# Thin attention of a four-layer decoder: value products in 32-column array tiles, four heads side by side

### Which function is being tuned?

```python
x = x + L0_attn(ln(x))        # 16 heads of 8, causal, alibi, softmax
x = x + L0_xattn(ln(x), ctx)  # 16 heads of 8, 77 keys, squared relu, masked, divided by its sum
x = x + L1_attn(ln(x))        # 16 heads of 8, all 512 keys, softmax, output scaled by a small network
x = x + L2_attn(ln(x))        # 16 heads of 8 twice: causal (g), and a window of 32 keys (l)
x = x + L3_xattn(ctx, ln(x))  # 16 heads of 8, 77 keys, softmax

def head(q, k, v, mask):      # every thin head; all in float32
    probs = softmax(q @ k.T * scale + mask)      # 512 x keys
    return probs @ v                             # 512 x 8
```

### Which lines change?

Each thin head gets 32 columns of v instead of 128 (8 values, 8 ones, 8 zeros, and so on, by `thin_heads`), and its product writes 32 partitions of PSUM. The four heads of a quad have the four column groups of TensorE, one behind the other in the program. Two quads with the ones and values in different halves of a strip share a bank. The plan of a thin sublayer is a new one (`plan_quads`): pairs of heads, with the odd pair of a quad half a head's tiles behind, twelve probability buffers (eight of them lie in what v no longer needs), more scores ahead of the first exponential, and fewer constant matmuls among them. At the end the two banks are copied to SBUF, and products with 0/1 matrices bring sums and values to the same partitions for the division. The rows of the output weights are put in the same order on the host. The new matrices are one more load at the start, and the clearing of v at the start is of 2,080 columns instead of 8,192.

```diff
@@ class Core
+    def thin_heads(self, t, g, offset, rows=128):
+
+        at = (CTX_V if t == 4 else t * THIN_V) + g * 256 + offset
+        v = self.v[0:rows, at:at + 2 * 136].rearrange("p (b r) -> p b r", r=136)[:, :, 0:128]
+        return v.rearrange("p b (i c) -> p b i c", c=32)[:, :, :, 0:8]
@@ class Attention
-            self.units = [tuple(range(h, h + 4)) for h in range(0, heads, 4)] if relu else \
-                [(0,), (1,)] + [(h, h + 1) for h in range(2, heads, 2)]
+            self.units = [(h, h + 1) for h in range(0, heads, 2)]
...
     def v_cols(self, pos, tile):
-        at = (4 if tile == "ctx" and not self.wide else len(self.key_tiles) - 1 if tile == "ctx" else tile) \
-            * self.vw + pos * 128
+        if not self.wide:
+            at = (CTX_V if tile == "ctx" else tile * THIN_V) + pos * 32
+            return slice(at, at + 32)
+        at = (len(self.key_tiles) - 1 if tile == "ctx" else tile) * self.vw + pos * 128
         return slice(at, at + 128)
...
+    def plan_quads(self):
+
+        tiles, pairs = self.step_tiles, len(self.units)
+        skew = len(tiles) // 2
+        slots = []
+        for at in range(pairs // 2 * len(tiles) + skew):
+            slot = []
+            for odd in range(2):
+                q, i = divmod(at - odd * skew, len(tiles))
+                if 0 <= q < pairs // 2:
+                    slot += [(p, tiles[i]) for p in self.units[2 * q + odd]]
+            slots.append(slot)
...
+        per_unit = 2 * len(self.score_steps)
+        total = self.heads * len(tiles)
+        lead = per_unit * 3 // 2 if skew else per_unit * 3
...
+        for slot in slots:
+            for i, (p, t) in enumerate(slot):
+                while not self.relu and guards <= self.unit_of[p]:
+                    score(done + 1)
+                    guard()
+                ev.append(("expo", p, t))
+                if self.relu:
+                    project(count)
+                count += 1
+                score(lead + count * len(scores) // total)
+                if i == 1:
+                    while waiting:
+                        ev.append(waiting.pop(0))
+            for q in {p // 4 for p, t in slot if p % 4 == 3}:
+                t = [t for p, t in slot if p == 4 * q + 3][0]
+                waiting.append(("value", q, t))
+                if t == tiles[-1] and q % 2:
+                    waiting.append(("lift", q // 2))
...
+    def probs_free(self, e, n):
+
+        if self.wide and n >= 4:
+            e.wait_ge(self.sub.s["valued"], n - 3)
+        elif not self.wide and n >= 12:
+            e.wait_ge(self.sub.s["valued"], max(self.used[x] for x in self.order[:n - 11]))
...
+    def value_quad(self, e, step):
+
+        co, s = self.sub.core, self.sub.s
+        _, q, tiles, _ = step
+        numbers = [self.order.index((pos, tiles)) for pos in range(4 * q, 4 * q + 4)]
+        opens = tiles == self.step_tiles[0] and q % 2 == 0
+        closes = tiles == self.step_tiles[-1] and q % 2 == 1
+        e.wait_ge(s["probs"], max(numbers) + 1)
+        for t, place in zip(tiles, self.places(tiles)):
+            first, m, _ = self.expo_queries(t)
+            for i, n in enumerate(numbers):
+                last = e.matmul(co.ps[STRIP * i:STRIP * i + STRIP, VALUE_BANK + q // 2, first:first + m],
+                                co.v[:, self.v_cols(4 * q + i, t)], self.probs(n)[:, place],
+                                start=opens and t == tiles[0], stop=closes and t == tiles[-1],
+                                skip_group_check=True)
+        last.then_inc(s["valued"], 1)
+
+    def move_tensor(self, e, i):
...
+        for name, out in zip(("sums", "values"), self.moved(i)):
+            for g in range(2):
+                at = (2 + g) * N + i * 128
+                last = e.matmul(out, co.move(f"{name}_{g}"), co.o[:, at:at + 128], start=g == 0, stop=g == 1,
+                                skip_group_check=True)
+            if i == 0 or name == "values":
+                last.then_inc(s["moved"], 1)
...
+    def divide_thin(self, e, link, i):
...
+        link(e.reciprocal(sums, moved))
...
+            ins = e.tensor_tensor(out, values, sums, ALU.mult)
+        ins.then_inc(s["finished"], 1)
```

More of the change, by code:

```diff
@@ L42 @@
 GROUPED = [4 * s + c for c in range(4) for s in range(4)]
+QUADED = [8 * g + 4 * b + i for i in range(4) for g in range(2) for b in range(2)]
 class Pack:
@@ L129, in by_head, with by_quad, moves @@
     return w.reshape(w.shape[0], -1, 8)[:, order, :].reshape(w.shape[0], -1)
+def by_quad(w):
+    return np.asarray(w).reshape(16, 8, -1)[QUADED].reshape(128, -1)
+def moves():
+    p = Pack()
+    strip, half = np.arange(128) // 32 * 32, np.arange(128) % 16
+    for name, source in (("sums", strip + 16 + half), ("values", strip + half)):
+        for g in range(2):
+            m = np.zeros((128, 128), np.float32)
+            to = np.arange(128)[np.arange(128) % 32 // 16 == g]
+            m[source[to], to] = 1
+            p.add(f"{name}_{g}", m)
+    return p
 def swap_pairs(w):
@@ L371, in packs @@
     return out
+THIN_V, CTX_V, MORE_P = 16 * 32, 8 * 1024, 4096
 BIG_V, BIG_O = 5 * 16 * 128 + 128, 8 * N
@@ L502, in value_sums, with move @@
             for g in range(2):
-                at = t * 2048 + g * 1024
-                ones = self.v[:, at:at + 8 * 136].rearrange("p (h r) -> p h r", r=136)
-                last = e.memset(ones[:, :, 64:72] if g == 0 else ones[:, :, 0:8], 1.0)
-        return last
+                last = e.memset(self.thin_heads(t, g, 16), 1.0)
+        return last
+    def thin_heads(self, t, g, offset, rows=128):
+        at = (CTX_V if t == 4 else t * THIN_V) + g * 256 + offset
+        v = self.v[0:rows, at:at + 2 * 136].rearrange("p (b r) -> p b r", r=136)[:, :, 0:128]
+        return v.rearrange("p b (i c) -> p b i c", c=32)[:, :, :, 0:8]
+    def move(self, name):
+        at, wide, _ = self.moves_at[name]
+        return self.moves[:, at:at + wide]
     def load_table(self, e, function, cell):
@@ L746, in bank, with score, project, guard @@
         return self.sub.core.ps[:, OUT_BANK if job in self.late else self.ring(job) % 6, :]
+    def plan_quads(self):
[9 more added lines that the diff above has]
+            slots.append(slot)
+        scores = [] if self.relu else [(p, t) for p in range(self.heads) for t in self.score_steps]
+        per_unit = 2 * len(self.score_steps)
+        total = self.heads * len(tiles)
+        lead = per_unit * 3 // 2 if skew else per_unit * 3
+        late = [(4 * c - 4 if self.relu else (4 * c - (2, 1)[side == "k"]) * per_unit // 2, (kind, side, c))
+                for kind, side, c in self.late]
+        ev, done, guards, count, waiting = [], 0, 0, 0, []
+        def score(upto):
+            nonlocal done, guards
+            while done < min(upto, len(scores)):
+                project(done)
+                ev.append(("score",) + scores[done])
+                if count == 0:
+                    ev.append(("warm",))
+                done += 1
+                if done > (guards + 1) * per_unit or done == len(scores):
+                    guard()
+        def project(at):
+            while late and late[0][0] <= at:
+                ev.append(late.pop(0)[1])
+        def guard():
+            nonlocal guards
+            if not self.relu and guards < pairs and (guards + 1) * per_unit <= done:
+                ev.append(("guard", guards))
+                guards += 1
+        score(per_unit)
+        if self.value_scale:
+            ev.append(("ka", "out"))
+        score(lead)
+        for slot in slots:
+            for i, (p, t) in enumerate(slot):
+                while not self.relu and guards <= self.unit_of[p]:
+                    score(done + 1)
+                    guard()
+                ev.append(("expo", p, t))
[11 more added lines that the diff above has]
+                    waiting.append(("lift", q // 2))
+        assert not late and guards == (0 if self.relu else pairs) and done == len(scores)
+        ev += waiting
+        for i in range(self.tiles):
+            ev += [("move", i), ("divide", 0, i)]
+        return ev
@@ L825, in plan @@
                 ev += [("divide", g // 2, i) for i in range(max(0, -1 - left), self.tiles)]
-        count, self.steps = {}, []
-        self.upto = {}
+        if not self.wide:
+            ev = self.plan_quads()
+        count, self.steps, self.used = {}, [], {}
+        self.upto, self.order = {}, []
         for e in ev:
             k = e[0]
-            if k in ("pair", "spread", "lift", "divide", "warm", "ka"):
+            if k in ("pair", "spread", "lift", "divide", "warm", "ka", "move"):
                 self.steps.append(e)
@@ L837, in plan @@
                 self.upto[(k, self.unit_of[e[1]])] = count[k]
-            if k == "value":
+            if k == "expo":
+                self.order.append((e[1], e[2]))
+            if k == "value" and self.wide:
                 self.upto[(k, e[1] // self.per_group)] = count[k]
```

(48 more changed lines are left out.)

77 lines of the change are left out of this document (46 added, 31 removed).

### What does the profiler show before the change?

The page is one execution under the profiler, slowest core; times in us unless marked ns, Lnnn a source line. Parts: engine busy times, 40 slices in busy tenths (PEclk is TensorE's granted clock), DMA queues, the critical chain, the costliest instruction groups (busy, mean ns, idle before and its releaser), DMA issues. The chain is left out here.

```text
span 1130.6 us, 13380 instructions; the slowest of 8 cores (1121.8 to 1130.6 us)
## 1 busy us (share of the span) xinstructions
PE 1013.7 (90%) x4651; PEld 620.0 (55%) x4651; DVE 667.2 (59%) x1446; ACT 498.2 (44%) x984; POOL 47.8 (4%) x53
## 2 busy tenths in 40 slices
PE   3999987989999889899987899879979998799988
PEld 1566533744555344555653566459635554677657
DVE  5555385565662656776636565466566854586454
ACT  1244452342444466655522234333357443675342
POOL 4000000000000200000031000000010000000100
PEclk9999978978999999999999899989999999899799
DMA  4000200020000000000000000100000002000400
GB/s 114 1 1 1 78 1 29 1 75 1 1 1 0 22 1 1 0 1 1 1 31 30 1 1 1 50 1 1 8 1 1 1 10 98 1 2 1 158 1 5
DMA packets 3355, 20.61 MB, mean 18 GB/s; under 512 B 653, under 2 KB 1114, under 8 KB 2522
## 3 DMA queue, kind: packets, MB, share of 16 engines
q1 hardware_dynamic: 3290, 19.75, 5.4%
HBM read 19.62 MB, written 0.13 MB: 17 GB/s over the span
## 5 line engine op out<-in xcount | busy, mean ns | idle before, releaser
L1410 PE MATMUL ps<-p,v 128*128 128x512 f32 (+6 forms) x944 | 364.3, 482 | 2.5 <-DVE p L1474 2.5
L1535 ACT ACTIVATE p<-ps 128x512 f32<-128x512 f32 (+6 forms) x392 | 197.9, 508 | 335.6 <-PE ps L1394 157.8
L515 PE MATMUL ps<-idle,identity_b 128*128 128x512 bf16 x603 | 178.3, 413 | 13.3 <-PEq L1612 9.1
L1410 PEld LDWEIGHTS ps<-p,v 128*128 128x128 f32 x944 | 161.5, 195 | 37.8 <-DVE p L1474 8.7
L1448 DVE TENSOR_REDUCE guard_thin<-ps 128x1 f32<-128x512 f32 (+4 forms) x256 | 122.3, 495 | 91.1 <-PE ps L1348 62.7
L1391 PE MATMUL ps<-q_heads,k_parts 128*128 128x512 f32 (+4 forms) x288 | 153.3, 546 | 7.2 <-DVE q_heads L1462 6.0
L1484 DVE RECIPROCAL sums<-sums 128x128 f32<-128x128 f32 x86 | 81.5, 948 | 71.2 <-ACT sums L1513 70.5
L1386 PE MATMUL ps<-q_high,k_both 128*128 128x512 f32 (+4 forms) x184 | 109.4, 595 | 2.2 <-DVE q_low L1457 2.1
L1345 PE MATMUL ps<-k_parts,q_heads 128*128 128x512 f32 (+4 forms) x256 | 105.1, 425 | 0.7 <-DVE guard_thin L1448 0.3
L1448 DVE TENSOR_REDUCE guard_wide<-ps 128x1 f32<-128x512 f32 (+1 forms) x128 | 82.2, 655 | 18.3 <-PE ps L1345 12.3
L515 PEld LDWEIGHTS ps<-idle,identity_b 128*128 128x128 bf16 x603 | 54.2, 105 | 70.3 <-issue 42.6
(11 more groups left out here) (323 smaller groups left out, 1358.5 us busy)
## 6 DMA issues: line engine op xcount, KB each, us to landing
gate_up<-in_L_ffn_gate_up SPq DMA_DIRECT2D x1, 2816.0 KB, 16.5
weights_odd<-in_L_ffn SPq DMA_DIRECT2D x1, 2135.0 KB, 8.0
weights_odd<-in_L_attn SPq DMA_DIRECT2D x1, 2113.0 KB, 10.1
weights_odd<-in_L_xattn SPq DMA_DIRECT2D x1, 2050.0 KB, 8.5
weights_odd<-in_L_ffn SPq DMA_DIRECT2D x1, 1540.0 KB, 8.1
weights_odd<-in_L_xattn SPq DMA_DIRECT2D x1, 1359.0 KB, 7.6
weights_even<-in_L_xattn SPq DMA_DIRECT2D x1, 832.5 KB, 5.3
weights_odd<-in_L_attn_g SPq DMA_DIRECT2D x1, 816.5 KB, 5.3
```

Source lines behind the costliest of these rows:

```text
L515: e.matmul(self.ps[:, bank, :], self.identity_b[:, :], self.idle[:, :], start=True, stop=True, skip_group_check=True)
L1410: last = e.matmul(ps[:, VALUE_BANK + g % 2, first:first + m], co.v[0:keys, self.v_cols(pos, t)], co.p[0:keys, n % 4, place], start=opens a ...
L1535: e.activation(co.p[0:keys, n % 4, 0:m], bank, ACT.Exp, scale=self.scale).then_inc(s["probs"], 1)
```

### What were the times without the change?

| quantity | value |
|---|---|
| time, median of 3 runs | 1132.54 us (1131.66 to 1132.95) |
| time of the profiled execution | 1132.4 us |
| its span | 1130.6 us |
| TensorE busy | 1013.7 us, 90% of the span |
| VectorE busy | 667.2 us, 59% |
| ScalarE busy | 498.2 us, 44% |
| value products, line 1410 (thin and wide) | 364.3 us, 944 instructions |
| exponentials, line 1535 | 197.9 us, 392 instructions |
| guard reductions of thin heads, line 1448 | 122.3 us, 256 instructions |

### What happened to the run time?

Change in run time: +4.7%.

The changed kernel takes 1187.17 us (median of 10 runs), the kernel before 1133.02 us beside it: 1.0468 times as long, 95% interval 1.0437 to 1.0498. It is slower by about 53 us.

What follows compares the result with a forecast made beforehand. TensorE was taken to bound every thin sublayer. About 55 us off the larger sublayers plus 8 in the small ones, less 8 (6 to 10) added, gave 1070 to 1077 us; predicted 1072, 8 times in 10 between 1045 and 1098.

Steps and rivals of the forecast that it cites:

- TensorE bounds every thin sublayer, and what is taken from it is gained: Thin sublayers: TensorE busy 108.7 of 110 us full-key, 88.0 of 89 first causal; VectorE bounds only after about 0.6 us lost.
- the longer lead of scores: Thin sublayers: scores started earlier, counted as an added cost, with tile-width changes perhaps 1 us in the larger ones.
- the changes of width: Larger thin sublayers: switching between tile widths, with the earlier scores, adds perhaps 1 us each.
- The clock: Full-key and first causal sublayers: busy times read at a granted clock of 0.98, no change forecast.
- Overlap of the four column groups: Value products: only neighbours overlap, a quad takes about five instruction lengths instead of eight, 40 to 50% off value time.
- an overlap of all four: Value products: all column groups run at once, VectorE becomes the bound, time near 1050 us; no separate chance given.
- The strongest way to a slower kernel: Value products: four column groups do not overlap at all, only additions remain, about 1142 us; slower in any way 0.05.
- The end of a sublayer: Before the division: four float32 matmuls of 128 columns per row tile add about 1 us in each of six sublayers.
- The small sublayers: Local and two context sublayers: a fifth as many columns, limited by VectorE or instruction count, 8 us more gain, an estimate.
- 55 to 62: Whole kernel: net gain in us after additions, the upper figure with the upper bound of the overlap.

### Why was the prediction wrong?

The main cause: the new order of the work in the thin sublayers makes the engines wait for each other, and this costs more than the shorter value products save. Two waits make up most of it. With sixteen probability buffers in place of twelve the kernel takes 1138.0 us instead of 1187.2, 49 us less; with the scores begun a pair of heads earlier as well it takes 1090.8 us, another 47 us less and 3.8 per cent under the kernel before. Together these waits, with what the granted clock gave back when they went, are worth 96 us, and the change lost 53.

Point by point:

- **TensorE bounds every thin sublayer, and what is taken from it is gained.** This is the step that failed. It was read from the order of the kernel before, and the change replaces that order: TensorE's idle time grew from 116.9 to 187.9 us. For the longer lead of scores and the changes of width together the prediction charged "perhaps 1 us" in each larger sublayer, and for the new order and its buffers nothing. With the new plan and value products as wide and as long as before, the kernel took 1254.1 us, 1.1037 times the kernel before: the plan by itself costs about 120 us, of them 118 in the thin sublayers. The plan also has fewer constant matmuls (447 where the kernel before has 603, by their weight loads); with 256 added the changed kernel was 11 us faster, so they are hardly the main part.
- **The twelve buffers.** They were not looked at. A value product of a quad needs the probabilities of its even pair, which are two slots of four exponentials older than those of its odd pair, and it stands in TensorE's queue behind two exponential products more. The thirteenth exponential wants a buffer that this product still has to read. So once in four key tiles ScalarE waits for the whole value block (2.63 and 1.91 us idle in the full-key sublayer, at full clock), and then TensorE for ScalarE. Four key tiles took 4.46 us, against 5.28 before, and with sixteen buffers 4.14 and 3.75 us. With wide value products the same wait was 5.04 us, with sixteen buffers the value block was no longer what released ScalarE.
- **The guards.** A pair's row maxima are reduced, turned by TensorE and added by VectorE before its first exponential product. The prediction counted the longer lead of scores as an added cost. In fact the lead is too short: the changed kernel's TensorE is idle 32.1 us before products that wait for this addition (6.0 us before the change). With sixteen buffers and the lead one pair longer that wait left the page, and the local sublayer went from 99.7 to 83.3 us; TensorE's score products then waited 18.2 us for the reductions instead.
- **The clock.** The prediction reckoned with 0.98 and had no term for a change. The clock fell to 0.68 in the first causal sublayer, where TensorE was busy 86 per cent instead of 98; in 20 us slices it was 0.50 from 80 to 140 us. It makes the loss much larger: the two causal sublayers and the local one, at 0.68, 0.73 and 0.80, lost 57.9 us, and the full-key one, at 0.86, gained 4.0. It came back to 0.80 with sixteen buffers, which add no work, and to 0.95 with the longer lead as well, which also adds 28 constant matmuls; so the waits of the new order had a large part in it. Neither idle time nor narrow products went with such a clock by themselves. With value products as wide as before under the new plan TensorE was busy 85 per cent of the first causal sublayer at 0.94; with the old plan and serial 32-column products it was busy 98 per cent at 0.97.
- **What the clock is worth.** With a constant matmul of 128 columns added to each of 256 key tiles the cores' clock rose from between 0.855 and 0.876 to between 0.918 and 0.937, and the time fell to 1176 us only. Between the profiles of the changed kernel and of the one with both waits gone, 91.5 us apart, 38.1 us are idle time of TensorE that went and 53.4 us are busy time that shrank, with no instruction less; the products for the exponential took 425 instead of 518 ns on average. That the clock accounts for most of these 53.4 us is inferred and was not measured apart. In the full-key sublayer the sixteen buffers took off 12.0 us at an unchanged mean clock of 0.86.
- **Overlap of the four column groups.** The prediction let only neighbours overlap, five instruction lengths for a quad instead of eight. The trace shows all four heads' first instructions starting within 0.02 us and the second ones 0.45 us later: two lengths. This step missed on the careful side. By the Trainium skill, "TensorE: Matmul & The Clock Gate", Part 3, The mechanism, such tiles start some 4 ns apart and the span is about that of one matmul; the trace agrees in kind, with starts 7 ns apart and one such span for each of the two instructions of a float32 product. For an overlap of all four the prediction had a time near 1050 us, with VectorE as the bound. The overlap came in full, and the kernel took 1187 us. The strongest way to a slower kernel that the prediction named, four groups that do not overlap at all, did not happen; the kernel became slower in a way that it did not name.
- **Changes of width.** The prediction gave them at most part of 1 us a sublayer. In the old plan with serial 32-column products a key tile took 1.64 us instead of 1.32, so a trip to 32 columns and back costs 0.32 us. The changed kernel makes 64 such trips (16 in each causal and in the full-key sublayer, 8 in the local, 4 in each context one): about 20 us, an estimate from that difference. The Trainium skill, "TensorEngine Tiling (Array Packing)", Key Properties, says that changing the tiling mode drains TensorE. The trace agrees: the next 128-column weight load starts 0.42 us after a wide value product starts and beside it, but 0.98 us after a narrow one starts, when that is nearly over. This is a part of why the gain stays smaller than the value time that went away.
- **The end of a sublayer.** The moves with 0/1 matrices were put at about 1 us in each of six sublayers. From the start of the last value product to the next norm the six took 46.9 us before and 69.7 us in the changed kernel: 23 us, not 6. In the second causal sublayer VectorE's first division now waits for these products, 32 instructions in 4.76 us. With sixteen buffers and the longer lead these stretches are still 67.3 us, so this cost stays in the kernel that is faster than before.
- **The small sublayers.** The prediction gave them a fifth of the columns of the large ones and 8 us of gain. By the code their value products have 1,376 columns per head against 4,608, three tenths. The local one lost 11.6 us and the two context ones lost 1.9 and 2.7; with sixteen buffers and the longer lead the local one gains 6.6 us, and the context ones stay slower than before.

With both waits gone the kernel gains 41 us, where the prediction had 55 to 62. That the two are not further apart is in part luck: the overlap is better than assumed, and the changes of width (about 20 us) and the ends of the sublayers (about 20 us) are dearer. Three things stay open: what the longer lead would give with twelve buffers, how much of its 47 us its 28 constant matmuls give, and how the last 41 us divide between overlap, width changes, ends and clock.

### What carries over to other kernels?

When a change brings a new order of the work, the bound of the old order does not carry over: for each ring of buffers count how many producers ahead of a buffer's last reader the next writer stands, and for each short chain through two engines (here score, maximum, turn, addition) how far ahead of its use it is started. A shorter product does not help while another engine waits for its end; a block of several products in one queue is a wait as long as the block for whoever needs a buffer from it. When a granted clock falls together with idle time, first look for the wait; filling the idle time with constant work gave back 11 us here, removing the waits 96. Products that gather a result at the end of a stage stand alone on the path, so count the whole stretch to the next stage: here 23 us in six sublayers, where the products' own length gave 6.

### What did the hardware show that I had not expected?

- Four float32 value products in four column groups ran fully side by side, two instructions each: the first ones start from 347.85 to 347.87, the second ones from 348.30 to 348.32, for 512 columns.
- A trip from 128-column to 32-column products and back cost 0.32 us a time at full clock, and 256 lone 32-column constant matmuls made the kernel 130 us slower, while as many of 128 columns made it 11 us faster.
- The granted clock was 0.50, the lower of its two levels (1.2 GHz), for 60 us on end (80 to 140 us of the changed kernel) with TensorE busy 84 per cent of that time; the engine's waits there were short ones, of at most 1.9 us, for ScalarE, VectorE and issue.
- Nearly the same busy share went with very different clocks in the first causal sublayer: 0.68 at 86 per cent with narrow value products in four column groups, 0.94 at 85 per cent with wide ones under the same plan.

```profile
80.00:140.00 60.00, 50.32 (x204) 28.11 (x203) 19.78 (x36) 15.53 (x37) 0.00 (x0) 0.50 0.00 1
```

The fence gives these 60 us of the changed kernel: the window, its length, and the busy us (and instructions) of TensorE (50.32), its weight loads, VectorE, ScalarE and GpSimd, then the granted clock, DMA share and GB/s.
